# Marking codes made a slot at a time and at other places, and the first two slots of the last unit normed on VectorE

## The diff under test

The codes of two halves of one slot are made by one operation (`code_slot`) from slot 6 on, with some exceptions; one semaphore counts all codes in their new order. The codes of the first eleven halves stand in another order and partly earlier: 2 and 4 ahead of `mix(0)`, 6, 8 and 10 ahead of `candidates(0)`, 3 ahead of `states(0)`. In the later units half 8u+15 is coded right behind `states` as before. In the last unit the first two slots are centred, normed and split by VectorE, as in unit 0. On TensorE, `to_rows` of the last unit stands ahead of the first decayed slot of the unit before it, not behind it.

```diff
--- before.py
+++ after.py
@@ -147,25 +147,26 @@
...
-        coded = [sem(f"coded{n}") for n in range(2)]
         x_loaded = [sem(f"x_loaded{c}") for c in range(3)]
         states_loaded = [sem(f"states_loaded{n}") for n in range(2)]
         tile_loaded = [sem(f"tile_loaded{u}") for u in range(RING)]
         N_CONST = 20
+        BY_VECTOR = (0, UNITS - 1)
 
         def normed_by(u, n):
 
-            return (n if n < 4 else n - 5) if u == 0 else u * GP - 5 + n
+            short = 5 if u in BY_VECTOR and n > 3 else 0
+            return (u * GP - 5 if u else 0) + n - short
 
 
         def unit_slots(u):
@@ -187,6 +188,16 @@
         def on_vector(n):
 
             return n % 4 == 3 or n == 2 * S - 3
+
+        CODED = [(n,) for n in (0, 2, 4, 6, 8, 10, 1, 3, 5, 7, 9)] + [(12, 13), (11,)]
+        for u in range(UNITS - 2):
+            CODED += [(8 * u + 14, 8 * u + 15)] if u == 0 else [(8 * u + 12, 8 * u + 13), (8 * u + 14,), (8 * u + 15,)]
+            CODED += [(8 * u + 16, 8 * u + 17), (8 * u + 18, 8 * u + 19)]
+        CODED += [(2 * S - 4, 2 * S - 3), (2 * S - 2, 2 * S - 1)]
+
+        def coded_by(n):
+
+            return next(k for k, halves in enumerate(CODED) if n in halves) + 1
 
         def weighed_by(n):
 
@@ -342,9 +353,9 @@
                 def after(n):
                     pool.wait_ge(gru_p, normed_by(u, n))
 
-                cols = slice(0 if u else 2, 4)
-                if u == 0:
-                    pool.wait_ge(first_norm, 1)
+                cols = slice(2 if u in BY_VECTOR else 0, 4)
+                if u in BY_VECTOR:
+                    pool.wait_ge(first_norm, 2 * BY_VECTOR.index(u) + 1)
                     pool.tensor_tensor(rs_t[:, 0:2], rs_t[:, 0:2], c_half, ALU.pow).then_inc(first_norm, 1)
                 pool.wait_ge(gru_v, (u + 1) * GV)
                 pool.tensor_tensor(rs_t[:, cols], var[:, cols], eps_4[:, cols], ALU.add).then_inc(gru_p, 1)
@@ -352,7 +363,7 @@
                 pool.tensor_tensor(rs_t[:, cols], rs_t[:, cols], half_4[:, cols], ALU.pow).then_inc(gru_p, 1)
                 after(2)
                 pool.tensor_tensor(rs_t[:, cols], rs_t[:, cols], scale_4[:, cols], ALU.mult).then_inc(gru_p, 1)
-                for pair in range(0 if u else 1, 2):
+                for pair in range(1 if u in BY_VECTOR else 0, 2):
                     n = 2 * pair
                     at = unit_slots(u)[n]
                     own = slice(4 * (u % 2) + n, 4 * (u % 2) + n + 2)
@@ -377,6 +388,7 @@
 
             pool.wait_ge(gru_v, UNITS * GV)
             pool.wait_ge(gru_p, normed_by(UNITS - 1, GP))
+            pool.wait_ge(first_normed, 12)
             pool.tensor_tensor(xs[:, :, :], xs[:, :, :], bias_1[:, None, :].to_broadcast((P, S, F)), ALU.add)\
                 .then_inc(bias_added, 1)
             load_run(pool, "pool")
@@ -445,7 +457,7 @@
 
             def weigh(n):
 
-                act.wait_ge(coded[n % 2], n // 2 + 1)
+                act.wait_ge(coded, coded_by(n))
                 if n >= DEPTH:
                     act.wait_ge(weights_used, n - DEPTH + 1)
                 elif n >= 4:
@@ -674,12 +686,17 @@
 
                 v = n % 2
                 half = pairs[:, half_at(n) * (TW // 2):(half_at(n) + 1) * (TW // 2)]
-                dve.tensor_tensor(half, room_pairs[:, v * (TW // 2):(v + 1) * (TW // 2)], half, ALU.add).then_inc(coded[v], 1)
+                dve.tensor_tensor(half, room_pairs[:, v * (TW // 2):(v + 1) * (TW // 2)], half, ALU.add).then_inc(coded, 1)
+
+            def code_slot(m):
+
+                both_halves = pairs[:, order[m] * TW:(order[m] + 1) * TW]
+                dve.tensor_tensor(both_halves, room_pairs, both_halves, ALU.add).then_inc(coded, 1)
 
             def weigh(n):
 
 
-                dve.wait_ge(coded[n % 2], n // 2 + 1)
+                dve.wait_ge(coded, coded_by(n))
                 if n >= DEPTH:
                     dve.wait_ge(weights_used, n - DEPTH + 1)
                 elif n == 3:
@@ -757,68 +774,84 @@
                     for n in (2 * pair, 2 * pair + 1):
                         dve.wait_ge(gru_v, u * GV + 8 + n + 2 * pair)
                         dve.bn_aggr(mean_var[:, n, :], moments[:, n, :]).then_inc(gru_v, 1)
-                    if u == 0 and pair == 0:
-                        first_centred()
-
-            def first_centred():
-
-                dve.wait_ge(gru_v, 11)
+                    if u in BY_VECTOR and pair == 0:
+                        first_centred(u)
+
+            def first_centred(u):
+
+                at, own = unit_slots(u)[0], 4 * (u % 2)
+                dve.wait_ge(gru_v, u * GV + 11)
                 dve.tensor_scalar(rs_t[:, 0:2], mean_var[:, 0:2, 1], EPS, None, ALU.add).then_inc(first_norm, 1)
+                if u >= 2:
+                    dve.wait_ge(weights_used, 8 * (u - 2) + 4)
                 for n in range(2):
-                    dve.tensor_scalar(h2[:, n, :], xs[:, n, :], mean_var[:, n, 0:1], 0.0,
+                    dve.tensor_scalar(h2[:, own + n, :], xs[:, at + n, :], mean_var[:, n, 0:1], 0.0,
                                       ALU.subtract, ALU.max).then_inc(first_normed, 1)
 
-            def first_rows():
-
-                dve.wait_ge(first_norm, 2)
-                dve.wait_ge(first_normed, 2)
+            def first_rows(u):
+
+                own, k = 4 * (u % 2), BY_VECTOR.index(u)
+                two = slice(own, own + 2)
+                dve.wait_ge(first_norm, 2 * k + 2)
+                dve.wait_ge(first_normed, 6 * k + 2)
                 for n in range(2):
-                    dve.tensor_scalar(h2[:, n, :], h2[:, n, :], rs_t[:, n:n + 1], SCALE, ALU.mult, ALU.mult).then_inc(first_normed, 1)
-                dve.wait_ge(first_normed, 4)
-                dve.tensor_tensor(rest[:, 0:2, :], h2[:, 0:2, :], h2_top[:, 0:2, :], ALU.subtract).then_inc(first_normed, 1)
-                dve.wait_ge(first_normed, 5)
-                dve.tensor_tensor(low_b[:, 0:2, :], rest[:, 0:2, :], rest_top[:, 0:2, :], ALU.subtract).then_inc(first_normed, 1)
+                    dve.tensor_scalar(h2[:, own + n, :], h2[:, own + n, :], rs_t[:, n:n + 1], SCALE, ALU.mult, ALU.mult).then_inc(first_normed, 1)
+                dve.wait_ge(first_normed, 6 * k + 4)
+                dve.tensor_tensor(rest[:, two, :], h2[:, two, :], h2_top[:, two, :], ALU.subtract).then_inc(first_normed, 1)
+                dve.wait_ge(first_normed, 6 * k + 5)
+                dve.tensor_tensor(low_b[:, two, :], rest[:, two, :], rest_top[:, two, :], ALU.subtract).then_inc(first_normed, 1)
 
             dve.wait_ge(lane_coded, 2 * S)
             dve.wait_ge(room_ready, 4)
             code(0)
-            mix(0)
             code(2)
             code(4)
+            mix(0)
+            code(6)
+            code(8)
+            code(10)
             candidates(0)
             dve.wait_ge(room_ready, NCH)
             code(1)
-            code(6)
+            code(3)
             states(0)
             mix(3)
             mix(1)
             new_rows(0)
-            first_rows()
+            first_rows(0)
             mix(2)
-            code(3)
             candidates(1)
             weigh(3)
             code(5)
             states(1)
-            for n in (7, 8, 9):
-                code(n)
+            code(7)
+            code(9)
             for u in range(UNITS):
                 if u + 1 < UNITS:
                     new_rows(u + 1)
+                    if u + 1 in BY_VECTOR:
+                        first_rows(u + 1)
                     weigh(8 * u + 7)
                 if u + 2 < UNITS:
                     candidates(u + 2)
-                for n in range(10 if u == 0 else 8 * u + 12, 8 * u + 15):
-                    if n < 2 * S:
-                        code(n)
-                if u + 2 < UNITS:
+                if u == 0:
+                    code_slot(6)
+                    code(11)
+                    states(2)
+                    code_slot(7)
+                elif u + 2 < UNITS:
+                    code_slot(4 * u + 6)
+                    code(8 * u + 14)
                     states(u + 2)
+                    code(8 * u + 15)
+                elif u + 2 == UNITS:
+                    code_slot(4 * u + 6)
+                    code_slot(4 * u + 7)
                 if u + 1 < UNITS:
-                    code(8 * u + 15)
                     weigh(8 * u + 11)
                 if u + 2 < UNITS:
-                    for n in range(8 * u + 16, 8 * u + 20):
-                        code(n)
+                    code_slot(4 * u + 8)
+                    code_slot(4 * u + 9)
 
                 if u == 1:
                     seen[flag_step.name] = 4
@@ -1039,10 +1072,12 @@
 
 
             for u in range(UNITS):
-                if u:
+                if u + 1 == UNITS - 1:
+                    to_rows(u + 1)
+                if u in BY_VECTOR:
+                    pe.wait_ge(first_normed, 6 * BY_VECTOR.index(u) + 6)
+                else:
```

(10 more changed lines are left out.)

## The program it belongs to

```python
# layer 0
h = relu(layernorm(x))
support = concat([(A > 0) @ h, (A < 0) @ h])
edge = gru_cell(support, h, ...)
node = gru_cell(attention(h, A) , h, ...)
x = x + diag(A) * edge + diag(A) * node
# layer 1: only the last 100 neighbours of a node count, each half of the next one
h = relu(layernorm(x))
mask = (adj != 0)
rank = cumsum(mask, axis=1); deg = rank[:, -1:]; k = minimum(deg, 100)
pos = rank - (deg - k)
w = mask * where(pos > 0, 0.5 ** (k - pos), 0)
out = w @ (h @ weight) + bias
x = x + out
```

## Where the time went without the edit

| what | value |
|---|---|
| time, median of 3 | 349.67 us (348.85 to 349.97) |
| time of the profiled execution | 349.66 us |
| its span | 347.6 us |
| TensorE busy | 334.7 us, 96% |
| VectorE busy | 265.9 us, 76% |
| ScalarE busy | 257.4 us, 74% |
| GpSimd busy | 148.0 us, 43% |
| chain that ended last | TensorE 80%, VectorE 10%, issue 3%, ScalarE 2%, GpSimd 2% |
| VectorE's codes outside the first stage (the line of `code`) | 64 operations, 47.4 us, mean 788 ns |

### Profiler output for the unedited kernel

The page is one execution under the profiler, slowest core; times in us unless marked ns, Lnnn a source line. Parts: engine busy times, 40 slices in busy tenths (PEclk is TensorE's granted clock), DMA queues, the critical chain, the costliest instruction groups (busy, mean ns, idle before and its releaser), DMA issues.

```text
span 347.6 us, 7379 instructions
## 1 busy us (share of the span) xinstructions
PE 334.7 (96%) x2752; PEld 163.8 (47%) x2755; DVE 265.9 (76%) x634; ACT 257.4 (74%) x258; POOL 148.0 (43%) x255
## 2 busy tenths in 40 slices
PE   7999999999999999999999999989799999999795
PEld 6344444444444444434444466754455555555454
DVE  3567677777767767777776876999999999999624
ACT  4667776857677668566767769799897988989800
POOL 5322443243234224323432000329295776966970
PEclk9999999999999999999999989999999999999999
DMA  7999999999999999999999202220020000000003
GB/s 267 391 415 399 377 371 381 354 350 347 347 346 345 353 349 354 355 350 341 347 348 346 89 2 62 63 62 0 3 60 2 2 2 1 2 3 0 2 4 127
DMA packets 13978, 72.29 MB, mean 208 GB/s; under 512 B 2993, under 2 KB 4209, under 8 KB 5745
## 3 DMA queue, kind: packets, MB, share of 16 engines
q1 hardware_dynamic: 13696, 71.69, 56.7%
q10 hardware_dynamic: 240, 0.07, 0.1%
HBM read 68.60 MB, written 1.05 MB: 200 GB/s over the span
## 4 chain that ended last, share of the span: by engine, by line
PE 80%; DVE 10%; issue 3%; ACT 2%; POOL 2%; DMA 1%; SPq 0%; DVEq 0%; ACTq 0%
PE ps L850 80%; DVE signs L677 5%; DMA tiles<-in_adj 1%; POOL h_f L365 1%; DVE signs L687 1%; DVE r_t L734 1%; ACT signs L458 1%; DVE r_t L732 1%; ACT h L458 1%; ACT counts L458 0%; DVE nn_t L722 0%; ACT nn_t L477 0%; POOL rs_t L352 0%; DVE h L687 0%; DVE nn_t L747 0%
## 5 line engine op out<-in xcount | busy, mean ns | idle before, releaser
L406 ACT ACTIVATE signs<-tiles 128x2048 fp8e4<-128x2048 f32 x64 | 121.8, 1904 | 46.0 <-DVE tiles L624 40.3
L850 PE MATMUL ps<-tiles,h 128*64 128x512 f32 x512 | 123.4, 604 | 0.9 <-DVE tiles L624 0.9
L323 POOL TENSOR_TENSOR rest_f<-h 128x64 f32<-128x64 f32 x32 | 18.1, 566 | 99.2 <-PE ps L850 90.9
L850 PEld LDWEIGHTS ps<-tiles,h 128*64 128x64 f32 x512 | 36.2, 140 | 51.1 <-issue 38.8
L556 DVE TENSOR_SCALAR signs<-signs 128x1024 uint16<-128x1024 uint16 x64 | 27.3, 426 | 42.2 <-PE ps L850 42.1
L850 PE MATMUL ps<-signs,low_b 128*64 128x512 fp8e4 (+1 forms) x364 | 58.9, 379 | 0.0
L850 PE MATMUL ps<-signs,rest_f 128*64 128x512 fp8e4 (+1 forms) x364 | 58.9, 379 | 0.0
L677 DVE TENSOR_TENSOR signs<-room_t,signs 128x1024 uint16<-128x1024 uint16 x64 | 47.4, 788 | 0.2 <-ACT room_t L444 0.2
L571 DVE TENSOR_TENSOR signs<-room_t,signs 128x1024 uint16<-128x1024 uint16 x64 | 46.5, 726 | 0.3
L458 ACT ACTIVATE signs<-signs,flag_off 128x2048 int16<-128x2048 uint8 x20 | 39.3, 1991 | 4.4 <-PE ps L850 4.3
L850 PE MATMUL ps<-signs,h 128*64 128x512 fp8e4 x256 | 38.3, 379 | 0.0
(11 more groups left out here) (139 smaller groups left out, 466.6 us busy)
## 6 DMA issues: line engine op xcount, KB each, us to landing
tiles<-in_adj SPq DMA_DIRECT2D x64, 1024.0 KB, 5.0
tiles<-tiles SPq DMA_DIRECT2D x16, 128.0 KB, 2.4
out<-xs SPq DMA_DIRECT2D x4, 256.0 KB, 2.9
xs<-in_x SPq DMA_DIRECT2D x5, 192.0 KB, 8.0
cell_w<-in_wie SPq DMA_DIRECT2D x2, 48.0 KB, 5.7
cell_w<-in_whe SPq DMA_DIRECT2D x2, 48.0 KB, 6.0
cell_w<-in_whn SPq DMA_DIRECT2D x2, 48.0 KB, 6.2
xs<-in_x SPq DMA_DIRECT2D x1, 64.0 KB, 2.0
```

Source lines behind the costliest of these rows:

```text
L323: pool.tensor_tensor(rest[:, k, :], hs, top, ALU.subtract).then_inc(staged, 1)
L406: act.activation(signs[:, it * (2 * N) + u * TW:it * (2 * N) + (u + 1) * TW].bitcast(FP8), tiles[:, u * TW:(u + 1) * TW], ACT.Sign, accum_ ...
L850: return pe.matmul(dst, lhsT, rhs, start=start, stop=stop, skip_group_check=True)
```

## Forecast, written ahead of the run

TensorE was taken to bound the second stage, with few waits; 1.2 + 0.3 + 1.8 = 3.3 us off 349.67 gave 346.4 us, range 345.3 to 347.9.

## Timing with the edit

Faster: a run takes 0.86% less time than it did.

The changed kernel takes 346.94 us in the median of 9 executions (345.46 to 349.64), the kernel before, beside it, 349.90 us in 9 (348.55 to 350.39). The ratio is 0.9914, 95% interval 0.9892 to 0.9936, so 3.0 us less in the medians. The profiled execution's own time is 346.23 us, its span 344.2 us, 3.4 us under the span of before.

What follows compares the result with a forecast made beforehand.

Steps and rivals of the forecast that it cites:

- The last wait: Last unit, TensorE at 328.98 us: VectorE has the first pair split before TensorE arrives, so all 1.82 us go.
- some 4 us ahead: Last unit: VectorE has the first pair ready near 323 us, 4 us before TensorE would arrive at 327.16.
- VectorE's extra work would fit: Last unit: VectorE's 1.1 us more delay its weights of the last halves, which have about as much slack.
- The early turn into rows: Last unit: the pair is ready 4 us ahead of TensorE even if the earlier turn brings nothing.
- the first wait: TensorE at 248.61 us, 1.69 us long, for VectorE's first operation of new rows: ends about 1.2 us earlier.
- the second: TensorE at 263.85 us, 0.74 us long, for VectorE's new rows: three more joined pairs move it a further 0.3 us.
- taking one half out of VectorE's busy stretch: VectorE between candidates and states of unit 2: half 10 made earlier takes 0.80 us off the stretch.
- joining four pairs: Same VectorE stretch in unit 2: 0.10 us saved for each pair of codes, together 0.4 us.
- The rival: Longer codes delay GpSimd's norms; TensorE waits 0.8 us in each of six units, 4.8 us, ending at 351.2; slower: 0.04.

## Afterwards

### Why the prediction was right, and where its terms were off

**The main cause.** TensorE bounds the second stage, and its work has not changed (334.7 and 334.6 us busy over the whole kernel). The gain is the idle time taken from it at two places. VectorE reaches the new rows of units 2 and 3 earlier, which brings TensorE 1.53 us forward by 262 us; and VectorE splits the last unit's first pair well before TensorE wants it, which removes a wait of 1.82 us for GpSimd. Together the last unit starts 3.42 us earlier in the trace, and the median time falls by 3.0 us, from 349.90 to 346.94 us, beside a forecast of 3.3.

**The last wait, forecast at 1.8 us: right.** The forecast was that VectorE would have the last unit's first pair of slots normed and split before TensorE comes, so that the wait for GpSimd goes whole. With VectorE's norm of that pair as the only change, the last unit started 1.90 us earlier and the kernel took 348.34 beside 349.87 us. With everything changed but this norm, TensorE waited 1.76 us there, and the kernel took 348.49 us. The forecast that the pair would be ready some 4 us ahead held too (4.4 us), as did the one that VectorE's extra work would fit: from the last unit to the end it takes 18.64 us, and 18.62 before.

**The early turn into rows, forecast to be unneeded: right, but only with VectorE's norm.** The change also sets the last unit's turn into rows ahead of the slot before it on TensorE. With it put back behind that slot, the time from the mark (the turn into rows of unit 0) to the last unit was the same to 0.01 us (106.00), and the kernel took 346.38 us. With the norm on GpSimd the early turn was not worthless: it shortened the last wait by 0.17 us, and the kernel took 348.49 us with it and 350.24 without it. The clock, below, accounts for most of that.

**The codes, forecast at 1.2 us for the first wait and 0.3 more for the second: right in sum, the two parts of the first mis-sized.** The two waits ended 1.12 and 1.53 us earlier, so the second by 0.41 more where 0.3 was forecast. For the first the forecast set 0.80 us for taking one half out of VectorE's busy stretch and 0.40 us for joining four pairs. With all halves coded apart again the places still brought 0.87 us, and the joining only 0.27, 0.07 us a pair instead of 0.10. By the starts of VectorE's operations the codes of that stretch took 5.76 us joined and 6.24 us apart, 0.48 us less. But GpSimd was slower beside them and still at work when VectorE made the weights among them, which took 1.42 instead of 1.21 us and gave 0.2 us back.

**The rival, that longer code operations hold GpSimd back: there, but off the path.** Between 246 and 300 us GpSimd's subtraction of the mean took 1111 ns on average in the changed kernel, 844 ns before, and 844 ns with the halves coded apart. The Trainium skill, "SBUF — State Buffer", section "SBUF: two separate sides", says that a VectorE instruction with two inputs in SBUF and a GpSimd instruction that reads SBUF lock each other out, and that the one that starts second waits for the whole instruction of the other. The trace agrees on GpSimd's side: the same subtraction took 0.40 us with VectorE idle (at 326.41 us in the changed kernel with the norm back on GpSimd), and it lengthens with VectorE's code operations, 813 ns on average before and 1310 ns for a joined pair. The rival set 0.8 us for each of six units. In unit 2 GpSimd took 0.54 us longer from its first operation to the split of the first pair (6.95 instead of 6.41 us), but in the changed kernel TensorE did not wait for it in any unit from 2 on; only at unit 1 it did, 0.29 instead of 0.22 us.

**What the prediction left out: the clock.** It counted each wait for its own length. With only the codes changed, and the norm and the turn as before, the last unit started 1.44 us earlier and the median time was 350.24 beside 349.87 us, no gain. After the last wait, there 1.93 us long, the granted clock fell from 1.00 to 0.50 for about 3 us and the rest took 1.67 us longer. With seven products of constants laid into that wait, and 0.41 us of it left, the clock stayed at 1.00, the rest took 18.75 instead of 20.29 us, and the kernel took 348.59 beside 350.29 us of the kernel before. The whole change is not hit there, since VectorE's norm removes that very wait; this is why the parts measured one by one (1.5 us for the norm, none for the codes) do not add up to 3.0 us. The Trainium skill, "TensorE: Matmul & The Clock Gate", section "What's actually happening", says that a hardware block sets the rate of TensorE's clock by how busy the engine has been recently. These traces agree: the clock fell behind a wait of 1.93 us and stayed up once most of that wait was filled.

**What stays open.** In the trace the gain is 3.4 us, in the medians 3.0. The profiled execution of the changed kernel is one of three of its nine with a mean granted clock of 0.995 (median 346.23 us); the six others have 0.984 to 0.988 (median 347.40). The kernel before had 0.995 in 19 of the 31 executions beside the first experiments. Where the six lost clock is not shown. It can be ahead of the second stage: with the turn into rows put back, a profiled execution with 0.988 had a long fall at 202 to 210 us and none behind it before its end. Or the wait of 1.86 us that is left at 247 us costs some executions a fall; no trace here shows one there in that kernel, only the one with the halves apart, where the wait was 2.50 us.

### What to carry to other kernels

Ask of each wait of the bounding engine who ends it, and by how much the end moves, not how long the wait becomes: the first wait here grew from 1.69 to 1.86 us while 1.1 us were won. Where an in-order engine ends a wait, work moved ahead of a point that another engine sets anyway can be worth its full duration (0.87 us here for one half of 0.80), and joining operations only what each of them costs beside its elements (0.27 us for four pairs). A part of a change that measures as nothing need not be worthless: look at the granted clock behind the waits that it leaves before you drop it.

### What the runs showed of the hardware that was not expected

- TensorE's clock fell from 1.00 to 0.50 after idle stretches of 1.93 us and 2.50 us within otherwise dense work, and stayed at 1.00 after 1.69, 1.76, 1.82, 1.86 and 1.87 us. With only the codes changed the time fell into two groups, 348.6 to 348.7 us (2 executions) and 349.9 to 350.6 us (8), so the fall may not come in every execution; one of the eight was profiled and none of the two.
- 1.7 us of products of constants in an idle stretch cost nothing and took 1.54 us off the rest of the kernel in the trace (20.29 to 18.75 us).
- Joining pays mostly beside GpSimd's work. A code of one half took 0.68 us with GpSimd idle and up to 0.89 beside it, a joined one 1.21 and up to 1.42: at most 0.2 us more for each operation, at either length. From start to start, two halves apart took 1.61 us where GpSimd worked (242.70 to 244.31), and a joined code 1.34 us (241.87 to 243.21). With GpSimd idle two halves took 1.21 us (four ran from 245.45 to 247.86), and a joined code 1.14 us (245.89 to 247.03).
